# Graph message-passing layer: three one-hot tiles per eight halves, one aggregation bank, biases filled by ScalarE

## Chip, cores and metric

One core of one Trainium2 chip runs the whole program. The metric is device time in microseconds, median over runs of one program. Engines are named as in the profile: PE (TensorE), DVE (VectorE), ACT (ScalarE), POOL (GpSimd), SP (SyncE, which here only issues DMAs).

## The reference

```python
# x: 3125 x 128, src/dst: 103125 edges sorted by dst, distances: 103125
row, col = src, dst
radial = exp(coeff * (distances[:, None] - offsets[None, :]) ** 2)      # 50 Gaussians
h = silu(concat([x[row], x[col], radial]) @ Wm1 + bm1)
h = silu(h @ Wm2 + bm2)
messages = h @ Wm3 + bm3
out = segment_sum(messages, col, num_segments=3125)
u = silu(concat([x, out]) @ Wu1 + bu1) @ Wu2 + bu2
u = silu(u @ Wi1 + bi1) @ Wi2 + bi2
return layernorm(x + u)
```

## The kernel before

**Split of the first layer.** `Wm1` has a part for the source node, one for the destination node and one for the radial features. Ahead of the edges PE computes `P = x Wm1a` and `Q = x Wm1b` for all nodes; P goes to the DRAM table `p_rows` and Q to `q_rows`. For each edge only row `src` of P is then needed.

**Halves and turns.** The edges are cut into 101 groups of 1024, and each group into two halves of 512 (four tiles of 128): 202 halves. Eight halves make a turn; half k of a turn uses slot k. Halves 0 to 7 are written out, then 24 turns follow in loops, then the last two halves (200, and 201, which holds only 213 edges, so two tiles). The first 19 turns (i loop) are called plain turns here; the last 5 (n loop) are update turns: they also carry a part of the update of nodes whose edges are all done.

**A half, on each engine.** The function `step` of each engine is one half `h`; the engines run them in order and meet through semaphores.
- POOL gathers rows of `p_rows` by indirect DMA, one instruction for each tile of 128 edges (L547), eight halves ahead, into `rows[:, k]`.
- PE `first_layer(h)` transposes the gathered tiles into a PSUM bank (L704) and adds the product of `left` (destination table and radial weights) with `feat` (L709). `second_layer(h-1)`: a 3-row product puts bias `bm2` into the bank `l2_ps` (L727), then four tiles of h1 times `w2half` (L730). `sum_over_dst(h-2)` sums h2 over destinations by one-hot matrices `hot` into a window of 64 nodes (L744), and at each second half of a group a product counts edges (L750). `window_product(g)` multiplies a group's window by `w3u` (L773).
- ACT: tanh of the first layer (L970), Square and Exp of half h+2 for the Gaussians (L923, L929), tanh of the second layer of half h-1 (L980).
- DVE: h1 (L1279), the copy of eight-halves-ahead indices (`take_index`, L1182), h2 (L1295), at even halves `take_sums` (L1206, L1208) and `hot_edges` (L1187), at odd ones `add_window` (L1216) and `count_hot` (L1194). Both window functions first read the group's first node into registers.

**One-hot tiles.** In half k = 1 of every plain turn two of the four tiles are not gathered. Their P rows come from a product with one-hot matrices instead: DVE builds `src_hot` by comparing a broadcast row of source indices `src_b` with node numbers (L1259, five instructions for each of five parts, in the halves k = 3 to 7), and PE multiplies the table P, split into `p_high` and `p_low`, by it (L721, ten products for each part, in the halves k = 4 to 7 and 0), accumulating in `bank[7]`. The next turn's half 1 uses `bank[7]` as its first-layer bank. POOL thus issues 30 gathers in a plain turn. In update turns there is no one-hot product: `bank[7]` belongs to the update's products (`update_b`, L784, in k = 2; `update_c`, L794, in k = 5), and POOL issues 32 gathers.

```python
def hot_tile(h, k, n):
    return loops(h) and k == HOT_HALF and n is None
```

**Banks.** PSUM has eight banks: 0 and 1 first layer, 2 and 3 second layer, 4 and 5 the sums of even and odd groups (`agg_ps[s]`), 6 a constant, 7 as above.

**Start.** PE transposes x, makes P and then Q; DVE copies P, ACT copies Q to SBUF; SP stores them, in program order with the other DMAs of its queue. Each group's first node (`base`) is stored as 101 separate 4-byte elements to `base_row` and loaded back as a row. ACT later copies P into `p_high`, waits for the first distances and relative indices (`near`), computes the Gaussians of two halves, and then adds `bu1` for seven chunks of the node update (L915), each after a product of PE (L658). The node update's x is centered by DVE in four pieces (L1173 to L1177).

**End.** After the last half the remaining node blocks are updated (`late_run`) and stored.

Of the kernel before, what the change touches and what calls it, by code (L numbers as in the profile page):

```python
# [39 lines left out]
I32 = mybir.dt.int32  # L40
ALU = mybir.AluOpType
# [3 lines left out]
P = 128  # L45
# [12 lines left out]
HOT_TILES = 2  # L58
# [3 lines left out]
def gnn_kernel(nc, x, src, dst, dist, Wm1, bm1, Wm2, bm2, Wm3, bm3, Wu1, bu1, Wu2, bu2, Wi1, bi1,  # L62
# [25 lines left out]
    with ExitStack() as ctx:  # L88
# [10 lines left out]
        base_row = nc.dram_tensor("base_row", (1, G), I32).ap()  # L99
# [27 lines left out]
        b2_row = sb("b2_row", [1, D])  # L127
        b2_part = sb("b2_part", [1, 3, D], BF16)
# [34 lines left out]
        base_i = sb("base_i", [P, 1], I32)  # L163
# [72 lines left out]
        base_stored = sem("base_stored")  # L236
        base_loaded = sem("base_loaded")
# [19 lines left out]
        l2_done = sem("l2_done")  # L257
        tanh2_done = sem("tanh2_done")
# [51 lines left out]
        early_run = (pieces[0:EARLY], early_up, bank[7:8], bank[7:8])  # L310
# [47 lines left out]
        def hot_tile(h, k, n):  # L358

            return loops(h) and k == HOT_HALF and n is None  # L360

        def pre_bank(h, k, n):

            return bank[7] if hot_tile(h, k, n) else pre_ps[k % 2]
# [28 lines left out]
        def _(sp):  # L393
# [11 lines left out]
            sp.dma_start(b2_row[:, :], row_of(bm2)).then_inc(b2_loaded, 16)  # L405
            sp.wait_ge(zeros_set, 1)
# [39 lines left out]
            for g in range(2):  # L446
                load_rel(g, g)
            sp.wait_ge(b2_loaded, 17)
# [3 lines left out]
            for c in range(NCH):  # L452
                store_rows(c, q_done, q_out, q_rows, q_stored)
            sp.wait_ge(src_done, 1)
            sp.dma_start(src_rows, src_f[0:GROWS, :]).then_inc(src_stored, 16)
            sp.wait_ge(base_loaded, 16)
# [72 lines left out]
        def _(pool):  # L529
# [9 lines left out]
            def gather(h, s, table=p_rows, tiles=HT):  # L539
# [6 lines left out]
                for j in range(tiles):  # L546
# [10 lines left out]
            with pool.If(is_fast(pool) > 0):  # L557
                with pool.Fori(0, LOOPS - EARLY) as i:
                    for k in range(SLOTS):
                        gather(i * SLOTS + (8 + k), k, tiles=HT - HOT_TILES if k == HOT_HALF else HT)  # L560
                with pool.Fori(0, EARLY) as n:
                    for k in range(SLOTS):
                        gather(n * SLOTS + (FIRST_EARLY + k), k)
                gather(H - 2, (H - 2) % SLOTS)
                gather(H - 1, (H - 1) % SLOTS, tiles=LASTT)
# [16 lines left out]
        def _(pe):  # L582
# [35 lines left out]
            for c in range(NCH):  # L618
# [4 lines left out]
                if c == 2:  # L623
# [3 lines left out]
                    nc.tensor.matmul(bank[4][:, 0:1], ones_f[0:G, :], wide[0:G, 0:1], start=True, stop=True).then_inc(wide_ps, 1)  # L627
            pe.wait_ge(src_done, 1)
            turn_table(src_f, src_ps, src_col_done)
            pe.wait_ge(w1b_loaded, 16)  # L630
            pe.wait_ge(base_done, 1)
            for c in range(NCH):
                times_x(c, w1b, bank[4:6], q_ps, q_done)
# [5 lines left out]
            def turn_weights():  # L639
                pe.wait_ge(weights_loaded, 16 * 16)  # L640
# [42 lines left out]
            def first_layer(h, g2, g4, k, chunk_n):  # L683
# [5 lines left out]
                ps = pre_bank(h, k, chunk_n)  # L689
                if early(h):  # L690
                    nc.tensor.matmul(ps[:, :], w1a[:, :], xg[:, h, :], start=True, stop=True)  # L691
                else:

                    tiles = n // TILE
                    if hot_tile(h, k, chunk_n):
                        tiles = HT - HOT_TILES
                    before = g4 * (16 * HT)
                    if hot_tile(h, k, chunk_n):
                        before = g4 * (16 * (HT - HOT_TILES)) + 16 * HOT_TILES
                    elif k == HOT_HALF and later(h, SLOTS):  # L700
                        before = g4 * (16 * HT) - 16 * HOT_TILES * (LOOPS - EARLY)
                    pe.wait_ge(gathered[k], before + 16 * tiles)
                    for j in range(tiles):
                        nc.tensor.matmul(ps[:, j * TILE:(j + 1) * TILE], rows[:, k, j, :], ident[:, :], is_transpose=True,  # L704
                                         start=j == 0 and not hot_tile(h, k, chunk_n), stop=True, skip_group_check=True)
# [6 lines left out]
            def sum_hot(r, part):  # L712
# [13 lines left out]
            def second_tiles(k, tiles):  # L726
                nc.tensor.matmul(l2_ps[k][:, 0:tiles * D], ones_bf[0:3, :],  # L727
                                 b2_rhs[:, 0:tiles, :].rearrange("p t d -> p (t d)"), start=True, stop=True)
# [723 lines left out]
```

## Time and profile before

| | us |
|---|---|
| median of 3 runs | 1012.68 (1011.88 to 1013.32) |
| time of the profiled execution | 1013.98 |
| its span, first to last instruction | 1011.9 |
| PE busy / DVE / ACT / POOL | 936.5 / 711.6 / 527.5 / 739.8 |
| halves 8 to 159 (19 plain turns), by the start of h1 on DVE | 90.10 to 786.02 |
| halves 160 to 199 (5 update turns) | 786.02 to 986.31 |
| mean granted clock of PE, share of 2.4 GHz | 0.967 |

A busy PE is an engine with an instruction in flight: matmuls overlap, so their start-to-start distance is what one costs, not its duration. POOL's gathers stand with 0.95 us each and some 0.30 us of issue in front of each.

### The profile page before, as it was taken

The page shows a single profiled execution, that of the slowest core. Times are in us where ns is not written, and L with a number is a line of the kernel's source. Part 1 is how long each engine was busy: PE and PEld are TensorE (multiplying, and loading weights), DVE is VectorE, ACT ScalarE, POOL GpSimd, SP SyncE. Part 2 cuts the span into 40 slices and gives each one's busy share as a digit, 9 for nine tenths or more (in the row PEclk, how much of TensorE's full clock was granted, in tenths as well). Part 3 has the DMA queues.
Part 4 walks back from the last instruction along what each step waited for, and adds up shares of the span by engine and source line. Part 5 has one row for each costly group of instructions (what it writes and reads, how often), then busy time and mean ns, then how long its engine had stood idle before and what let it go on. Part 6 is the DMA issues. An engine that isn't in the chain of part 4 may idle for free.

```text
span 1011.9 us, 22235 instructions
## 1 busy us (share of the span) xinstructions
PE 936.5 (93%) x6132; PEld 712.2 (70%) x6132; DVE 711.6 (70%) x1738; ACT 527.5 (52%) x882; POOL 739.8 (73%) x784
## 2 busy tenths in 40 slices
PE   6599999999999999999999999999999888888885
PEld 5467777877777787687687777677677555666563
DVE  5668877787787787678678677678677555555555
ACT  2565555555555555455555455455455554655554
POOL 6477777777777777777777777777777777777772
PEclk8799999999999999999999999999999999989996
DMA  9744444344444434434434434443443333434322
GB/s 201 191 118 114 113 119 107 102 115 116 118 112 116 110 99 116 116 94 116 116 94 116 116 101 111 114 109 104 113 111 104 103 102 102 109 95 110 92 71 65
DMA packets 67544, 112.59 MB, mean 111 GB/s; under 512 B 20241, under 2 KB 43298, under 8 KB 67526
## 3 DMA queue, kind: packets, MB, share of 16 engines
q1 hardware_dynamic: 37894, 58.95, 21.1%
q0 software_dynamic: 24576, 50.38, 20.3%
q10 hardware_dynamic: 5056, 3.04, 1.5%
q8 instruction: 8, 0.13, 0.1%
q14 instruction: 10, 0.08, 0.0%
HBM read 106.51 MB, written 5.79 MB: 111 GB/s over the span
## 4 chain that ended last, share of the span: by engine, by line
PE 38%; POOL 38%; issue 14%; DMA 4%; DVE 2%; ACT 1%; POOLq 1%; DVEq 0%; SPq 0%; ACTq 0%
POOL rows L547 38%; PE bank L730 9%; PE bank L709 8%; PE bank L744 7%; PE bank L721 6%; PE bank L704 4%; PE bank L727 3%; DMA rows<-p_rows,index 1%; DMA base_row<-base_i 1%; DMA feat<-in_dst_dram 1%; PE bank L773 1%; DMA near<-rel_rows 1%; PE bank L658 1%; DVE src_hot L1259 0%; PE bank L691 0%
## 5 line engine op out<-in xcount | busy, mean ns | idle before, releaser
L547 POOL DMA_INDIRECT rows<-p_rows,index x752 | 717.4, 954 | 241.2 <-issue 217.7
L970 ACT ACTIVATE th<-bank 128x512 f32<-128x512 f32 x202 | 120.5, 596 | 388.2 <-PE bank L709 388.2
L1279 DVE SCALAR_TENSOR_TENSOR h<-th,bank 128x512 f32<-128x512 f32 x202 | 138.3, 685 | 164.7 <-ACT th L970 162.6
L730 PE MATMUL bank<-w2half,h 128*128 128x128 f32 x1612 | 238.0, 291 | 0.0
L730 PEld LDWEIGHTS bank<-w2half,h 128*128 128x128 f32 x1612 | 199.4, 194 | 47.6 <-issue 47.4
L709 PE MATMUL bank<-feat,left 128*128 128x512 f32 x404 | 213.9, 612 | 0.0
L744 PE MATMUL bank<-hot,h 128*128 128x64 f32 x1612 | 208.5, 272 | 0.0
L744 PEld LDWEIGHTS bank<-hot,h 128*128 128x128 f32 x1612 | 197.1, 193 | 0.1
L1295 DVE SCALAR_TENSOR_TENSOR h<-th,bank 128x512 f32<-128x512 f32 x202 | 137.5, 681 | 69.4 <-ACT th L980 62.2
L1259 DVE TENSOR_SCALAR src_hot<-src_b,node 128x256 fp32r<-128x256 f32 x500 | 157.6, 379 | 0.0
L704 PE MATMUL bank<-ident,rows 128*128 128x128 f32 x752 | 118.7, 279 | 41.6 <-DMA rows<-p_rows,index 41.5
L980 ACT ACTIVATE th<-bank 128x512 f32<-128x512 f32 x202 | 120.4, 596 | 53.6 <-PE bank L730 51.7
L923 ACT ACTIVATE feat<-near,offset 128x512 f32<-128x512 f32 x202 | 144.0, 713 | 5.7 <-DMA near<-rel_rows 5.7
L929 ACT ACTIVATE feat<-feat,rate 128x512 f32<-128x512 f32 x202 | 144.1, 713 | 0.1
L721 PE MATMUL bank<-src_hot,p_high 128*128 128x256 f32 x495 | 130.7, 300 | 0.2 <-DVE src_hot L1259 0.2
L727 PEld LDWEIGHTS bank<-b_rhs,ones_bf 3*128 3x128 bf16 x202 | 18.4, 91 | 155.3 <-issue 153.1
L721 PE MATMUL bank<-src_hot,p_low 128*128 128x256 f32 x495 | 122.6, 282 | 0.0
L704 PEld LDWEIGHTS bank<-ident,rows 128*128 128x128 f32 x752 | 84.4, 143 | 50.1 <-issue 42.5
L1194 DVE TENSOR_REDUCE hot_count<-hot 128x64 f32<-128x512 f32 x101 | 104.4, 1033 | 0.0
L721 PEld LDWEIGHTS bank<-src_hot,p_low 128*128 128x128 f32 x495 | 94.8, 191 | 0.0
L721 PEld LDWEIGHTS bank<-src_hot,p_high 128*128 128x128 f32 x495 | 94.2, 190 | 0.3 <-issue 0.3
L727 PE MATMUL bank<-b_rhs,ones_bf 3*128 3x512 bf16 x202 | 79.6, 394 | 0.0
(152 smaller groups left out, 569.3 us busy)
## 6 DMA issues: line engine op xcount, KB each, us to landing
near<-rel_rows SPq DMA_DIRECT2D x101, 256.0 KB
near<-in_edge_weight_dram SPq DMA_DIRECT2D x100, 200.0 KB
rows<-p_rows,index POOLq DMA_INDIRECT x752
left<-q_rows SPq DMA_DIRECT2D x101, 32.0 KB
src_b<-src_rows ACTq DMA_DIRECT2D x20, 128.0 KB
p_rows<-p_out SPq DMA_DIRECT2D x6, 256.0 KB, 4.1
q_rows<-q_out SPq DMA_DIRECT2D x6, 256.0 KB, 4.1
out_dram<-p_out SPq DMA_DIRECT2D x5, 256.0 KB, 2.3
```

What stands on the lines that cost most here:

```text
L547: nc.gpsimd.indirect_dma_start(rows[:, s, j, :], None, table, bass.IndirectOffsetOnAxis(ap=index[:, s, j:j + 1], axis=0)).then_inc(gathere ...
L704: nc.tensor.matmul(ps[:, j * TILE:(j + 1) * TILE], rows[:, k, j, :], ident[:, :], is_transpose=True, start=j == 0 and not hot_tile(h, k, c ...
L709: nc.tensor.matmul(ps[:, 0:n], left[:, s, :], feat[:, s, at:at + n], start=False, stop=True, skip_group_check=True).then_inc(pre_done, 1)
L721: mm = nc.tensor.matmul(bank[7][:, HALF - HOT_COLS:HALF], table[:, part * PART + b, :], src_hot[:, part % 2, b, :], start=part == 0 and b ...
L727: nc.tensor.matmul(l2_ps[k][:, 0:tiles * D], ones_bf[0:3, :], b2_rhs[:, 0:tiles, :].rearrange("p t d -> p (t d)"), start=True, stop=True)
L730: mm = nc.tensor.matmul(l2_ps[k][:, j * D:(j + 1) * D], h1[:, k, j * TILE:(j + 1) * TILE], w2half[:, :], start=False, stop=True, skip_grou ...
L744: return nc.tensor.matmul(agg_ps[s][:, 0:WIN], h2_tile, hot[:, s, t, :], start=t == 0, stop=True, skip_group_check=True)
L923: nc.scalar.activation(feat[:, s, at:at + HALF], near[:, s, at:at + HALF], ACT.Square, bias=offset[:, :]).then_inc(square_done, 1)
L929: nc.scalar.activation(feat[:, s, at:at + HALF], feat[:, s, at:at + HALF], ACT.Exp, scale=rate[:, :])\
L1259: m = nc.vector.tensor_scalar(src_hot[:, part % 2, b, :], src_b[:, :], node[:, part * PART + b:part * PART + b + 1], None, ALU.is_equal)
L1279: nc.vector.scalar_tensor_tensor(out=h1[:, k % 2, 0:size], in0=th1[:, k % 2, 0:size], scalar=1.0, in1=pre_bank(h, k, n)[:, 0:size], op0=AL ...
L1295: nc.vector.scalar_tensor_tensor(out=h2[:, (k - 1) % 2, 0:size], in0=th2[:, (k - 1) % 2, 0:size], scalar=1.0, in1=l2_ps[(k - 1) % 2][:, 0: ...
```

## The change

- `HOT_TILES` 2 becomes 3: POOL skips the first three tiles of half k = 1, in all 24 turns, and the last half (201) gathers nothing. 29 gathers in every turn. `src_hot` and its products are 384 columns wide.
- One aggregation bank (`bank[4]`) for all groups; `bank[5]` goes to the update's early products; `bank[7]` stays with the one-hot products throughout.
- With one bank, `take_sums` of a group moves from two halves after it to the odd half right after its last sum, behind `count_hot`; `add_window` moves to the even half, behind h2; `window_product` moves to even halves.
- `bm2` is no longer put into `l2_ps` by a PE product, except for halves 0 and 1: ACT copies a broadcast `b2_all` into the bank in `step(h)`, after h2 of half h-2 was read, and PE accumulates onto it.
- At the start: `base` is turned by a PE product instead of through DRAM; stores of P go ahead without a wait; `rel_rows` is stored after them; Q is stored ahead of `b2_rhs`; ACT does the seven chunks with `bu1` ahead of the first Gaussians; the copies of P to `p_high` move into the halves 0 to 4; a quarter of the centering moves forward.

```diff
-HOT_TILES = 2
+HOT_TILES = 3
-        pre_ps, l2_ps, agg_ps = bank[0:2], bank[2:4], bank[4:6]
+        pre_ps, l2_ps, agg_ps = bank[0:2], bank[2:4], bank[4]
-        early_run = (pieces[0:EARLY], early_up, bank[7:8], bank[7:8])
+        early_run = (pieces[0:EARLY], early_up, bank[5:6], bank[5:6])
-            return loops(h) and k == HOT_HALF and n is None
+            return k == HOT_HALF and (loops(h) or h == H - 1)
...
@@ SP
             for c in range(NCH):
                 store_rows(c, p_done, p_out, p_rows, p_stored)
-                if c == 1:
-                    sp.wait_ge(base_done, 1)
-                    sp.dma_start(base_row.rearrange("a g -> g a"), base_i[0:G, :]).then_inc(base_stored, 16)
-                    sp.wait_ge(rel_done, 1)
-                    sp.dma_start(rel_rows, dst_f[0:GROWS, :]).then_inc(rel_stored, 16)
-                if c == 3:
-                    sp.wait_ge(base_stored, 16)
-                    sp.dma_start(base_sb[:, :], base_row).then_inc(base_loaded, 16)
+            sp.wait_ge(rel_done, 1)
+            sp.dma_start(rel_rows, dst_f[0:GROWS, :]).then_inc(rel_stored, 16)
...
@@ PE
-                nc.tensor.matmul(l2_ps[k][:, 0:tiles * D], ones_bf[0:3, :],
-                                 b2_rhs[:, 0:tiles, :].rearrange("p t d -> p (t d)"), start=True, stop=True)
+                if not filled:
+                    nc.tensor.matmul(l2_ps[k][:, 0:tiles * D], ones_bf[0:3, :],
+                                     b2_rhs[:, 0:tiles, :].rearrange("p t d -> p (t d)"), start=True, stop=True)
...
                 if later(h, 2):
-                    pe.wait_ge(h2_ready, h - 1)
-                second_tiles(k % 2, half_edges(h) // TILE).then_inc(l2_done, 1)
+                    pe.wait_ge(b2_filled, h - 1)
+                second_tiles(k % 2, half_edges(h) // TILE, later(h, 2)).then_inc(l2_done, 1)
...
-                    if later(g, 2):
-                        pe.wait_ge(z_added, g * 2 - 2)
+                    if later(g, 1):
+                        pe.wait_ge(z_added, g * 2 - 1)
+                elif later(g, 1):
+                    pe.wait_ge(z_added, g * 2)
...
-                if k % 2 == 1 and later(h, 5):
+                if k % 2 == 0 and later(h, 4):
                     window_product(g - 2, (k // 2) % 2)
...
-                if n is None and k >= SLOTS - HOT_PARTS + 1 and (loops(h) or h < SLOTS):
+                if k >= SLOTS - HOT_PARTS + 1 and (loops(h) or h < SLOTS):
                     sum_hot(g4, k - (SLOTS - HOT_PARTS + 1))
-                if n is None and k == 0 and loops(h):
+                if k == 0 and (loops(h) or h == H - 2):
                     sum_hot(g4 - 1, HOT_PARTS - 1)
...
@@ ACT, in step, behind the Exp of half h + 2
+                if later(h, 2) and (loops(h) or h < H):
+                    act.wait_ge(h2_ready, h - 1)
+                    nc.scalar.activation(l2_ps[k % 2][:, :].rearrange("p (t d) -> p t d", d=D),
+                                         b2_all[:, :].rearrange("p (a d) -> p a d", a=1).broadcast_to([P, HT, D]),
+                                         ACT.Copy).then_inc(b2_filled, 1)
...
@@ DVE, in step
-                    if later(g, 2):
-                        dve.wait_ge(seg_done, h - 2)
-                        take_sums(g - 2, s)
...
-                if k % 2 == 1 and later(g, 2):
-                    add_window(g - 2, s)
+                if k % 2 == 0 and later(g, 2):
+                    b = group_base(g - 2)
+                    dve.wait_ge(seg_done, h - 1)
+                    add_window(g - 2, s, b)
                 if k % 2 == 1 and (loops(g) or g < G):
                     dve.wait_ge(hot_ready, g + 1)
                     count_hot(s).then_inc(count_ready, 1)
+                if k % 2 == 1 and later(g, 1):
+                    b = group_base(g - 1)
+                    dve.wait_ge(seg_done, h - 1)
+                    take_sums(g - 1, 1 - s, b)
```

How DVE's order moves in a plain turn, from the end of half k = 3 (its `src_hot` part 0) into half k = 4. Before:

```order
L1295 SCALAR_TENSOR_TENSOR h<-th,bank 128x512
L1200 TENSOR_LOAD base_sb
L1200 ISA x2
L1214 REGISTER_ALU
L1216 ISA
L1216 TENSOR_TENSOR z<-z,bank 128x64
L1301 REGISTER_ALU
L1194 TENSOR_REDUCE hot_count<-hot 128x64
L1253 ISA
L1255 REGISTER_ALU
L1259 TENSOR_SCALAR src_hot<-src_b,node 128x256 x5
```

And now:

```order
L1297 SCALAR_TENSOR_TENSOR h<-th,bank 128x512
L1305 REGISTER_ALU
L1199 TENSOR_REDUCE hot_count<-hot 128x64
L1205 ISA
L1205 TENSOR_LOAD base_sb
L1205 ISA x2
L1210 REGISTER_ALU
L1211 COPY win_sum<-bank 128x64
L1213 ISA
L1213 SCALAR_TENSOR_TENSOR z<-bank,b3u,z 128x64
L1258 ISA
L1260 REGISTER_ALU
L1264 TENSOR_SCALAR src_hot<-src_b,node 128x384 x5
```

The window addition left this half, the two instructions of `take_sums` came in between the count and the five `src_hot` instructions, which grew by half.

DVE in half k = 4 of an update turn (h2 of half k = 3 is the first row; the `xg` row is the update's second silu, for which PE's `update_c` in half 5 waits). Before:

```order
L1187 TENSOR_TENSOR hot<-bank,rel_col 128x512
L1295 SCALAR_TENSOR_TENSOR h<-th,bank 128x512
L1228 SCALAR_TENSOR_TENSOR xg<-xg 128x512
L1276 REGISTER_ALU
L1279 SCALAR_TENSOR_TENSOR h<-th,bank 128x512
```

And now:

```order
L1297 SCALAR_TENSOR_TENSOR h<-th,bank 128x512
L1205 TENSOR_LOAD base_sb
L1205 ISA x2
L1219 REGISTER_ALU
L1221 ISA
L1221 TENSOR_TENSOR z<-z,bank 128x64
L1264 TENSOR_SCALAR src_hot<-src_b,node 128x384 x5
L1233 SCALAR_TENSOR_TENSOR xg<-xg 128x512
```

The silu now stands behind the window addition and five `src_hot` instructions.

SP's queue at the start, from the first store of P. Before:

```order
L429 DMA p_rows<-p_out 128x4x128 x2
L436 DMA base_row<-base_i 101x1
L438 DMA rel_rows<-dst_f 112x1024
L429 DMA p_rows<-p_out 128x4x128 x2
L441 DMA base_sb<-base_row 1x101
L429 DMA p_rows<-p_out 128x4x128 x2
L429 DMA p_rows<-p_out 128x128
L419 DMA near<-in_edge_weight_dram 50x1024 x2
L423 DMA near<-rel_rows 64x1024 x2
```

And now:

```order
L431 DMA p_rows<-p_out 128x4x128 x6
L431 DMA p_rows<-p_out 128x128
L437 DMA rel_rows<-dst_f 112x1024
L421 DMA near<-in_edge_weight_dram 50x1024 x2
L425 DMA near<-rel_rows 64x1024 x2
L431 DMA q_rows<-q_out 128x4x128 x6
```

The store and the reload of the 101 elements are gone, and the seven stores of P stand in a row.

## Rows read from the trace of the kernel before

**Rows 1.** Stretches: start:end, us, busy PE, PEld, DVE, ACT, POOL, PEclk, DMA share, GB/s.

```profile
240.00:280.00 40.00, 40.00 (x277) 31.14 (x277) 30.99 (x76) 22.66 (x38) 30.26 (x32) 1.00 0.44 116
...
640.00:680.00 40.00, 38.01 (x254) 29.07 (x252) 28.03 (x71) 19.84 (x34) 30.24 (x32) 0.96 0.41 106
...
840.00:880.00 40.00, 33.54 (x206) 23.79 (x205) 22.67 (x48) 21.35 (x36) 30.24 (x33) 0.96 0.39 101
```

**Rows 2.** POOL's timeline, one gather: start us, us, engine, line, instruction, count, idle before.

```profile
369.30 0.95 POOL L547 DMA_INDIRECT rows<-p_rows,index  x1 [0.30 <-issue]
```

**Rows 3.** DVE's timeline: h1 of halves 8, 160 and 200.

```profile
90.10 0.69 DVE L1279 SCALAR_TENSOR_TENSOR h<-th,bank 128x512 f32<-128x512 f32 x1 [0.40 <-ACT th L970]
...
786.02 0.69 DVE L1279 SCALAR_TENSOR_TENSOR h<-th,bank 128x512 f32<-128x512 f32 x1 [0.32 <-ACT th L970]
...
986.31 0.69 DVE L1279 SCALAR_TENSOR_TENSOR h<-th,bank 128x512 f32<-128x512 f32 x1 [1.00 <-ACT th L970]
```

**Rows 4.** PE's timeline in one plain turn, from half 1 to the next half 1.

```profile
234.62 0.38 PE L704 MATMUL bank<-ident,rows 128*128 128x128 f32 x2
...
247.00 0.39 PE L727 MATMUL bank<-b_rhs,ones_bf 3*128 3x512 bf16 x1
247.31 1.16 PE L730 MATMUL bank<-w2half,h 128*128 128x128 f32 x8
...
249.12 0.36 PE L721 MATMUL bank<-src_hot,p_high 128*128 128x256 f32 x1
...
250.40 0.60 PE L704 MATMUL bank<-ident,rows 128*128 128x128 f32 x4
250.84 1.02 PE L709 MATMUL bank<-feat,left 128*128 128x512 f32 x2
...
270.13 0.38 PE L704 MATMUL bank<-ident,rows 128*128 128x128 f32 x2
```

**Rows 5.** DVE's timeline in half 3 of the same turn.

```profile
245.31 0.69 DVE L1295 SCALAR_TENSOR_TENSOR h<-th,bank 128x512 f32<-128x512 f32 x1 [0.39 <-issue]
...
246.29 1.02 DVE L1194 TENSOR_REDUCE hot_count<-hot 128x64 f32<-128x512 f32 x1
247.22 1.58 DVE L1259 TENSOR_SCALAR src_hot<-src_b,node 128x256 fp32r<-128x256 f32 x5
```

**Rows 6.** DVE groups by line and shape: count, busy us, mean ns of one, idle before.

```profile
L1259 DVE TENSOR_SCALAR src_hot<-src_b,node 128x256 fp32r<-128x256 f32 x500 | 157.6, 379 | 0.0
...
L1119 DVE TENSOR_SCALAR dst_f<-dst_f,base 101x1024 f32<-101x1024 f32 x1 | 0.7, 745 | 0.0
```

**Rows 7.** ACT's timeline in half 3 of that turn.

```profile
243.27 0.60 ACT L970 ACTIVATE th<-bank 128x512 f32<-128x512 f32 x1 [0.94 <-PE bank L709]
...
245.17 0.71 ACT L929 ACTIVATE feat<-feat,rate 128x512 f32<-128x512 f32 x1
```

**Rows 8.** PE's timeline in an update turn: half 5's update product.

```profile
849.30 1.05 PE L794 MATMUL bank<-wi2c,xg 128*128 128x128 f32 x8
```

**Rows 9.** PE's timeline at the first wait for a gather.

```profile
421.81 0.71 PE L704 MATMUL bank<-ident,rows 128*128 128x128 f32 x4 [2.15 <-DMA rows<-p_rows,index]
422.31 1.92 PE L709 MATMUL bank<-feat,left 128*128 128x512 f32 x2
```

**Rows 10.** SP's timeline at the start.

```profile
32.52 0.24 SPq L441 DMA_DIRECT2D base_sb<-base_row  x1
32.80 1.66 SPq L429 DMA_DIRECT2D p_rows<-p_out  x3
```

**Rows 11.** POOL's, ACT's and PE's timelines at the start.

```profile
38.60 0.95 POOL L547 DMA_INDIRECT rows<-p_rows,index  x1 [12.15 <-DMA p_rows<-p_out]
...
41.49 0.72 ACT L923 ACTIVATE feat<-near,offset 128x512 f32<-128x512 f32 x1 [5.70 <-DMA near<-rel_rows]
...
45.94 2.07 PE L658 MATMUL bank<-xt,wu1a 128*128 128x512 f32 x2 [11.16 <-ACT z L915]
...
55.69 1.02 PE L709 MATMUL bank<-feat,left 128*128 128x512 f32 x2
```

More of the change, by code:

```diff
@@ L447, in _ @@
                 load_rel(g, g)
+            for c in range(NCH):
+                store_rows(c, q_done, q_out, q_rows, q_stored)
             sp.wait_ge(b2_loaded, 17)
@@ L538, in _, with gather @@
             nc.gpsimd.memset(ones_f[:, :], 1.0).then_inc(pool_const, 1)
-            def gather(h, s, table=p_rows, tiles=HT):
+            def gather(h, s, table=p_rows, first=0):
                 if early(h):
@@ L545, in gather @@
                 pool.sem_inc(index_seen, 1)
-                for j in range(tiles):
+                for j in range(first, HT):
                     nc.gpsimd.indirect_dma_start(
@@ L557, in _ @@
             with pool.If(is_fast(pool) > 0):
-                with pool.Fori(0, LOOPS - EARLY) as i:
+                with pool.Fori(0, LOOPS) as i:
                     for k in range(SLOTS):
[L560 to L563, printed above, removed]
+                        gather(i * SLOTS + (8 + k), k, first=HOT_TILES if k == HOT_HALF else 0)
                 gather(H - 2, (H - 2) % SLOTS)
-                gather(H - 1, (H - 1) % SLOTS, tiles=LASTT)
                 pool.wait_ge(early_up["rstd_done"], 1)
@@ L627, in _ @@
                     nc.tensor.matmul(bank[4][:, 0:1], ones_f[0:G, :], wide[0:G, 0:1], start=True, stop=True).then_inc(wide_ps, 1)
+            pe.wait_ge(base_done, 1)
+            nc.tensor.matmul(bank[5][0:1, 0:G], base[0:G, 1:2], ident[0:G, 0:G], start=True, stop=True)\
+                .then_inc(base_ps, 1)
             pe.wait_ge(src_done, 1)
@@ L692, in first_layer @@
                 else:
[L694 to L698, printed above, removed]
-                        before = g4 * (16 * (HT - HOT_TILES)) + 16 * HOT_TILES
[L700 to L703, printed above, removed]
+                    first = HOT_TILES if hot_tile(h, k) else 0
+                    if hot_tile(h, k):
+                        before = g4 * (16 * (HT - HOT_TILES)) + 16 * HOT_TILES
+                    else:
+                        before = g4 * (16 * HT)
+                    if n == HALF:
+                        pe.wait_ge(gathered[k], before + 16 * (HT - first))
+                    for j in range(first, n // TILE):
                         nc.tensor.matmul(ps[:, j * TILE:(j + 1) * TILE], rows[:, k, j, :], ident[:, :], is_transpose=True,
-                                         start=j == 0 and not hot_tile(h, k, chunk_n), stop=True, skip_group_check=True)
+                                         start=j == 0 and not hot_tile(h, k), stop=True, skip_group_check=True)
                 pe.wait_ge(radial_ready, h + 1)
@@ L905, in _ @@
                     .then_inc(q_done, 1)
-            act.wait_ge(p_done, NCH)
-            for c in range(NCH):
-                bs = chunk_blocks[c]
-                nc.scalar.activation(p_high[:, bs.start:bs.stop, :], p_out[:, bs.start:bs.stop, :], ACT.Copy).then_inc(high_done, 1)
             def add_bu1(c):
@@ L969, in step @@
                         act.wait_ge(h1_ready, h - 1)
-                    nc.scalar.activation(th1[:, k % 2, 0:size], pre_bank(h, k, n)[:, 0:size], ACT.Tanh, scale=0.5)\
+                    nc.scalar.activation(th1[:, k % 2, 0:size], pre_bank(h, k)[:, 0:size], ACT.Tanh, scale=0.5)\
                         .then_inc(tanh1_done, 1)
@@ L1103, in _ @@
                 .then_inc(wide_done, 1)
-            def copy_p(c):
-                bs = chunk_blocks[c]
-                dve.wait_ge(p_ps, c + 1)
-                nc.vector.tensor_copy(p_out[:, bs.start:bs.stop, :],
-                                      bank[2 + c % 2][:, 0:len(bs) * D].rearrange("p (b d) -> p b d", d=D)).then_inc(p_done, 1)
-            for c in range(2):
-                copy_p(c)
             dve.wait_ge(wide_ps, 1)
@@ L1317, in _ @@
             center_wi2()
-            for n in range(4):
+            for n in range(1, 4):
                 center_x(NB * n // 4, NB * (n + 1) // 4)
```

140 lines of the change are left out of this document (78 added, 62 removed).

## The prediction

> **What bounds the kernel now.** I read the stretches first [rows 1]. At 240 us PE is busy all of 40 us, at 640 us 38.0, in the update turns 33.5. POOL shows 30.2 in all three, which looks like slack and is none: a gather is 0.95 us behind 0.30 us of issue [rows 2], 1.25 us each, so 32 in 40 us is POOL without a pause. Both engines are within a few per cent of the limit.
>
> Then the length of a turn. On PE it is 270.13 - 234.62 = 35.51 us [rows 4] where PE never waits. On POOL, 30 x 1.25 = 37.5 us. POOL starts with a lead of some 30 us: its first gather from P is at 38.60 [rows 11], sixteen of them end at about 59.6, and PE needs the next one's half at 90.10 [rows 3]. It loses 2.0 a turn; PE first waits for a gather at 421 us [rows 9], in the ninth turn of the loop. From there each second turn has such a wait, with the granted clock at half behind it: the first-layer pair takes 1.92 us there [rows 9] against 1.02 [rows 4]. The 19 plain turns take 786.02 - 90.10 = 695.9 us, 36.6 each, the 5 update turns 200.3, 40.05 each [rows 3], which is POOL's 32 x 1.25 = 40.0.
>
> The start has one long wait of each engine [rows 10, 11]: SP issues the last three stores of P only at 32.80, behind the reload of 101 elements at 32.52, which waits for their store; POOL waits 12.15 us for these stores; ACT waits 5.70 us for `near`, with the seven bias additions behind it, for which PE waits 11.16. The first layer of half 0 runs at 55.69.
>
> **The change, part by part** (us for a turn; sum against the profiled execution's 1013.98, which is 1.3 over the median of the runs).
>
> *POOL.* 29 gathers in every turn: 29 x 1.25 = 36.3. Its lead of 30, some 8 of which a gather needs to be made and land, covers 22: over 24 turns POOL holds PE up only if a turn of PE is shorter than 36.3 - 22/24 = 35.4. So what counts from here on is PE's own turn.
>
> *PE, removed.* The bias product: 247.31 - 247.00 = 0.31 [rows 4], eight halves: -2.5. One transposed tile: four take 0.44 (250.84 - 250.40), so -0.1.
>
> *PE, added.* Ten one-hot products of 256 columns take 250.40 - 249.12 = 1.28 [rows 4], 0.12 each. With 384 columns, 128 columns more at 2.4 GHz are 0.053: 50 x 0.053 = +2.7. Bounds: 0.05 (columns alone) and 0.06 (everything grows by half), 2.5 to 3.0. I take 2.7: 35.51 - 2.6 + 2.7 = 35.6 of work.
>
> *DVE, wider `src_hot`.* 256 columns last 379 ns, 1024 columns of the same kind of operation 745 [rows 6]: 0.48 ns a column, so +0.06 us an instruction, +0.33 a part, +1.6 a turn. The other bound is that it grows by half, 0.13 an instruction and 0.66 a part. I take 0.33, since 1024 columns in 745 ns exclude the other slope. DVE goes from 30.99 of 40 us [rows 1], 27.5 a turn, to 29.1 of 36.
>
> *The wait that this makes.* PE wants part 0 in half 4. In the turn shown that was at 249.12, and DVE had it ready at 247.22 + 1.58 = 248.80 [rows 4, 5]: 0.3 to spare. Now PE is there 2 x 0.31 earlier, 248.50, and DVE 0.33 later, 249.13 (`take_sums`, three tenths, takes the room that the window addition and its register loads leave between 245.31 and 246.29). The wait is up to 0.6; a part of it is lost elsewhere anyway, so I take 0.5. Parts 1 to 4 each have a PE half of 5.2 us (0.46 + 0.96 + 1.0 + 0.9 + 1.8) against a DVE half of about 5, and I count nothing. **A plain turn: 36.1**, bounds 35.6 and 36.4. 19 x 36.1 = 686: -10.
>
> *ACT fills the bank.* Four operations a half become five, 0.6 more: of 4.5 us about 3.3 are used. In halves 1 to 3, which have no one-hot products on PE, the fill must be ready 3.2 us after the first layer's end; tanh starts there at 243.27, Exp at 245.17 [rows 7] and 0.3 earlier now, the fill at 245.5, ending 246.2 where PE wants it at 246.4. Nothing, with 0.2 as cover.
>
> *One aggregation bank.* PE's window product waits for `take_sums` of the half before. DVE: h2 at 245.31 [rows 5], count 0.6 behind it, `take_sums` 0.9 behind that, done at 247.3; PE wants the bank at 247.5. Nothing, with 0.2 as cover, in halves 2 and 4; in 6 and 0 PE's one-hot products lie between.
>
> *Update turns.* PE's 35.6 and the two update products: one of 1.05 [rows 8] and one like a first-layer pair, 1.02 [rows 4], less overlap 1.9: 37.5. `update_c` in half 5 needs the silu that DVE now does behind part 1: DVE in half 4 after 249.1: h1 0.6, index 0.1, `hot` 0.6, h2 0.6, window 0.6, `src_hot` 1.9, silu 0.6, so 254.1; PE has ended its first layer at 249.2 + 1.8 + 1.4 = 252.4. A wait of 1.7, and the 0.5 of part 0: 39.7. A gap of that length drops the clock in some turns (2.15 did [rows 9]), at up to 1.8; I take 0.4 on the mean. **40.1**, bounds 39 and 41.5: five turns are 0 against 200.3.
>
> *First eight halves.* Five parts 0.53 longer, six bias products less, -1.9, and DVE's split of P next to part 0, 1.0: +1.8 (0 to 3).
>
> *Start.* The element store and reload go: the last store of P is issued at about 25.5 rather than 34.5, so POOL starts near 30 and `near` can land near 35. ACT's seven additions start when Q is copied, about 32.5, at PE's 0.9 each: 39.5; Square and Exp of two halves (0.7 each) 42.3, two bank copies 43.4. SP: seven stores of Q (0.75 each), `b2_rhs` 2.0, `src_rows` 0.8, register loads 3.3, the first Q window issued at 43.5, landing near 45. Half 0 at 45 rather than 55.69 [rows 11]: -10.5 (-4 to -12).
>
> *End.* Part 4 of the last turn ahead of the last halves, 1.8, less the last half's two transposes: +1.5.
>
> **Sum:** -10 + 0 + 1.8 - 10.5 + 1.5 = -17.2. 1013.98 - 17.2 = 996.8, less the 1.3: **995.5 us**.
>
> **A rule against the change.** The gathers show 1.25 us each with one-hot work on DVE and without: POOL is busy 30.24 of 40 us at 640 us and 30.24 at 840 us [rows 1]. So wider DVE instructions cost POOL nothing in my sum. The Trainium skill, "SBUF — State Buffer", "Who interferes with whom", says that a VectorE operation in a 2-port mode and GpSimd lock each other out of a shared port pair; by that rule wider `src_hot` would delay gathers. The trace doesn't show it for this pair; it is rival D.
>
> **Rivals.**
> - *A, everything covered (0.15).* No wait for part 0 or `update_c` and all of the start: plain turns at 35.6 (-19.5), update turns 39 (-5), start -12: 983. For: the covers are of the size of my reading error. Against: DVE's order is fixed, and the silu clearly stands behind part 1.
> - *B, the start is held by something else (0.13).* The queue to DRAM stays backed up and only 2 us are gained: 1004. For: I see when SP issues a transfer, not what keeps its queue. Against: SP's wait is on the elements alone, and everything late at the start hangs on it [rows 10, 11].
> - *C, the single bank becomes a chain (0.07): slower.* Sums, take, product and addition of a group now follow each other through one bank, four times a turn, with 0.2 us to spare in two of them. If each handover waited 0.3 it would be 96 x 0.3 = 29 over the sum: 1024. It is slower than before from 0.2 a handover on. Against: the cover exists in each case by the rows.
> - *D, port lock (0.01).* Each part of `src_hot` holds POOL for its 1.9 us: 36.3 + 9.6 = 45.9 a turn, 24 x 46 from 60 us on, above 1150. The turns before, 30 gathers in 37.5 us with 8 us of `src_hot`, speak against it.
> - *E, the change doesn't do what it says.* If the last half or the update turns still gathered four tiles in half 1, POOL would be at 40 in them: 5 turns of 40, as now. That is inside my range; the order of instructions shows 29, so no chance of its own.
>
> **How the numbers follow.** My forecast has 0.64 and its own range is 989 to 1003. 984 to 1008 takes in A nearly, B and the upper bounds of the turns, and leaves C, D and the far ends out. A measurement tells 0.2%, 2 us, from no change: faster 0.89, same 0.03, slower 0.08 (C and D).
>
> **What would show it.** Right: POOL waits now and then for DVE's index, PE never for a gather; 36.1 between h1 of half k of one plain turn and the next; a wait of about 0.5 ahead of part 0 and of 1.7 ahead of `update_c`; half 0 near 45. Wrong: waits of PE at the window product (C), at the bank's fill, or gaps in the gathers' 1.25 (D); a plain turn outside 35.6 to 36.4; a start later than 50.

## The result and the profile after

The changed kernel takes **980.32 us** (median of 4 runs, 978.84 to 981.42) where the kernel before takes 1012.28 in the runs beside it: 0.9683 of it, 95% interval 0.9663 to 0.9702. It is faster, by nearly twice what I forecast, and below the low end of my range. The profiled execution took 981.39 us, its span is 979.5.

The stretches, as in [rows 1] (columns as there):

```profile
240.00:280.00 40.00, 39.66 (x272) 34.55 (x270) 32.82 (x82) 25.15 (x45) 30.25 (x33) 1.00 0.40 111
640.00:680.00 40.00, 39.58 (x271) 34.49 (x270) 32.87 (x83) 25.15 (x45) 30.55 (x32) 1.00 0.45 116
840.00:880.00 40.00, 38.62 (x258) 32.68 (x257) 30.44 (x75) 25.32 (x46) 30.55 (x32) 1.00 0.41 107
```

PE now works 39.6 and 38.6 of 40 us where it had 38.0 and 33.5. DVE's timeline, h1 of halves 0, 8, 160 and 200 (the last three answer to [rows 3]):

```profile
48.75 0.69 DVE L1284 SCALAR_TENSOR_TENSOR h<-th,bank 128x512 f32<-128x512 f32 x1 [3.71 <-ACT th L962]
...
83.04 0.69 DVE L1284 SCALAR_TENSOR_TENSOR h<-th,bank 128x512 f32<-128x512 f32 x1 [0.25 <-ACT th L962]
...
761.90 0.69 DVE L1284 SCALAR_TENSOR_TENSOR h<-th,bank 128x512 f32<-128x512 f32 x1 [0.29 <-ACT th L962]
...
951.93 0.68 DVE L1284 SCALAR_TENSOR_TENSOR h<-th,bank 128x512 f32<-128x512 f32 x1
```

They split the 32.4 us between the two spans (1011.9 and 979.5). "Before" is from the same rows of the other trace; there h1 of half 0 starts at 57.46.

| stretch | before | after | difference | predicted |
|---|---|---|---|---|
| to h1 of half 0 | 57.46 | 48.75 | -8.7 | -10.5 |
| halves 0 to 7 | 32.6 | 34.3 | +1.7 | +1.8 |
| 19 plain turns | 695.9 | 678.9 | -17.1 | -10 |
| 5 update turns | 200.3 | 190.0 | -10.3 | 0 |
| behind h1 of half 200 | 25.6 | 27.6 | +2.0 | +1.5 |

Nearly all that was missed lies in the turns; the start gained 1.8 us less than forecast. Sixteen of the 19 plain turns take 34.8 to 35.8 us (34.85 is usual), three take 39.4 to 39.8. PE's list of waits (us in total, times, longest) says which:

```profile
PE bank L698 <- DMA rows<-p_rows,index: 13.4, 10, 3.4
PE bank L595 <- DMA xn<-in_x_dram: 9.8, 3, 4.2
PE bank L715 <- DVE src_hot L1264: 6.7, 19, 1.1
PE bank L791 <- DVE xg L1233: 5.3, 5, 1.1
```

In the kernel before, the first row had 37 waits and 41.5 us. Three long ones are left; the first, in PE's timeline:

```profile
514.31 0.63 PE L698 MATMUL bank<-ident,rows 128*128 128x128 f32 x4 [3.41 <-DMA rows<-p_rows,index]
514.77 1.22 PE L703 MATMUL bank<-feat,left 128*128 128x512 f32 x2
```

Behind this wait of PE the granted clock falls from 2.4 GHz to half (1.2 GHz) at 515.5, within the pair, which takes 1.22 us for 1.02, and it is back at 2.4 GHz by 520. That turn takes 39.4 us, 4.6 more than usual, for a wait of 3.4.

The third row is the wait for part 0, 0.26 in a usual turn, the fourth `update_c`'s. PE's timeline at part 0, over the second layer of a half without one-hot products (L703 first layer, L725 second, L770 window product), and at `update_c`:

```profile
238.24 0.45 PE L715 MATMUL bank<-src_hot,p_high 128*128 128x384 f32 x1 [0.26 <-DVE src_hot L1264]
...
245.43 1.02 PE L703 MATMUL bank<-feat,left 128*128 128x512 f32 x2
246.29 1.05 PE L725 MATMUL bank<-w2half,h 128*128 128x128 f32 x8
247.18 0.33 PE L770 MATMUL bank<-win_sum,w3u 128*128 128x64 f32 x2
...
782.87 1.16 PE L791 MATMUL bank<-wi2c,xg 128*128 128x128 f32 x8 [0.92 <-DVE xg L1233]
```

From the first-layer pair over the second layer to the next product it is now 0.86 + 0.89 = 1.75 us.

POOL's side: the gathers between 100 and 750 us, grouped by line (count, busy us, mean ns of one, idle before), in the kernel before:

```profile
L547 POOL DMA_INDIRECT rows<-p_rows,index x519 | 492.6, 949 | 158.3 <-issue 150.1 <-DVE index L1182 8.2
```

and now:

```profile
L543 POOL DMA_INDIRECT rows<-p_rows,index x513 | 493.9, 963 | 156.3 <-issue 145.7 <-DVE index L1187 10.7
```

Busy and idle over the count give a period: (492.6 + 158.3) / 519 = 1.254 us before and (493.9 + 156.3) / 513 = 1.267 now. The gathers have become slower. Taken one by one, the 182 gathers that overlap a `src_hot` comparison last 0.996 us on the mean, the 330 others 0.942. POOL needs 36.8 us for the 29 of a turn (36.4 at the period of before) against PE's 34.85, so it loses its lead and PE waits.

### The profile page after: what moved, and what is told of

It is laid out like the page before. It is cut to its first block, busy times and chain, and to the rows that moved or that the text cites. A ratio compares the mean times of both kernels' runs of the same rounds, so it can differ in the third digit from the quotient of the medians.

```text
span 979.5 us, 22842 instructions
## 1 busy us (share of the span) xinstructions
PE 926.9 (95%) x6158; PEld 795.4 (81%) x6158; DVE 762.4 (78%) x1863; ACT 604.0 (62%) x1080; POOL 715.2 (73%) x748
## 4 chain that ended last, share of the span: by engine, by line
PE 48%; POOL 26%; issue 12%; DVE 6%; DMA 3%; ACT 2%; DVEq 1%; POOLq 0%; SPq 0%; ACTq 0%
POOL rows L543 26%; PE bank L715 13%; PE bank L703 9%; PE bank L725 8%; PE bank L739 8%; PE bank L698 4%; DVE src_hot L1264 3%; DMA rows<-p_rows,index 2%; DMA xn<-in_x_dram 1%; PE bank L770 1%; DVEq L1205 1%; ACT th L972 1%; ACT feat L915 1%; PE bank L791 1%; PE bank L781 1%
## 5 line engine op out<-in xcount | busy, mean ns | idle before, releaser
L543 POOL DMA_INDIRECT rows<-p_rows,index x716 | 692.6, 967 | 220.4 <-issue 205.7
L725 PEld LDWEIGHTS bank<-w2half,h 128*128 128x128 f32 x1612 | 209.4, 193 | 102.7 <-issue 101.3
L715 PE MATMUL bank<-src_hot,p_high 128*128 128x384 f32 x625 | 221.3, 354 | 6.8 <-DVE src_hot L1264 6.7
L1264 DVE TENSOR_SCALAR src_hot<-src_b,node 128x384 fp32r<-128x384 f32 x625 | 224.8, 424 | 0.0
L725 PE MATMUL bank<-w2half,h 128*128 128x128 f32 x1612 | 217.2, 278 | 0.4 <-ACT bank L978 0.4
L715 PE MATMUL bank<-src_hot,p_low 128*128 128x384 f32 x625 | 210.9, 337 | 0.0
L739 PE MATMUL bank<-hot,h 128*128 128x64 f32 x1612 | 209.4, 273 | 0.5 <-DVE z L1221 0.5
L703 PE MATMUL bank<-feat,left 128*128 128x512 f32 x404 | 209.2, 600 | 0.0
L739 PEld LDWEIGHTS bank<-hot,h 128*128 128x128 f32 x1612 | 198.0, 193 | 0.7 <-issue 0.7
L698 PE MATMUL bank<-ident,rows 128*128 128x128 f32 x716 | 112.8, 276 | 13.7 <-DMA rows<-p_rows,index 13.4
L715 PEld LDWEIGHTS bank<-src_hot,p_high 128*128 128x128 f32 x625 | 117.7, 188 | 9.6 <-DVE src_hot L1264 7.5
L978 ACT ACTIVATE bank<-b_all 128x512 f32<-128x512 f32 x200 | 119.8, 599 | 0.0
L715 PEld LDWEIGHTS bank<-src_hot,p_low 128*128 128x128 f32 x625 | 117.8, 188 | 0.0
L698 PEld LDWEIGHTS bank<-ident,rows 128*128 128x128 f32 x716 | 85.1, 142 | 22.4 <-issue 18.8
L1192 DVE TENSOR_TENSOR hot<-bank,rel_col 128x512 f32<-128x512 f32 x101 | 68.9, 682 | 0.0
```

The costliest lines, as they stand in the source:

```text
L543: nc.gpsimd.indirect_dma_start(rows[:, s, j, :], None, table, bass.IndirectOffsetOnAxis(ap=index[:, s, j:j + 1], axis=0)).then_inc(gathere ...
L703: nc.tensor.matmul(ps[:, 0:n], left[:, s, :], feat[:, s, at:at + n], start=False, stop=True, skip_group_check=True).then_inc(pre_done, 1)
L715: mm = nc.tensor.matmul(bank[7][:, 0:HOT_COLS], table[:, part * PART + b, :], src_hot[:, part % 2, b, :], start=part == 0 and b == 0 and t ...
L725: mm = nc.tensor.matmul(l2_ps[k][:, j * D:(j + 1) * D], h1[:, k, j * TILE:(j + 1) * TILE], w2half[:, :], start=False, stop=True, skip_grou ...
L739: return nc.tensor.matmul(agg_ps[:, 0:WIN], h2_tile, hot[:, s, t, :], start=t == 0, stop=True, skip_group_check=True)
L1264: m = nc.vector.tensor_scalar(src_hot[:, part % 2, b, :], src_b[:, :], node[:, part * PART + b:part * PART + b + 1], None, ALU.is_equal)
```

## The experiments

Two questions: what is a bias product worth (I had 0.31 us a half), and what slows the gathers? And each remaining part of the change on its own. "Turn" is the distance of h1 of half k from one plain turn to the next where no gather is late. The diffs are shortened or condensed. The kernel before took 1012.3 us beside the changed kernel and 1013.3 to 1015.1 beside the experiments, so a difference of 1 or 2 us between two medians says little; ratios are against the kernel before, run alongside.

**x1: only the fill, in the kernel before.**

```diff
+ ACT, step(h): Copy b2_all -> l2_ps[h % 2]
- PE: 3-row product of b2_rhs
```

> The kernel before with one part of the change alone: ACT fills the bank with the bias and PE's bias product goes (halves 2 to 201). Theory A, the product costs its 0.31 us: the plain turns in which PE doesn't wait last 35.51 - 2.5 = 33.0. Theory B, it also costs its neighbours some 0.15: 31.5 to 31.9. Either way POOL's 30 gathers a turn (37.5 us) bound the kernel from the fourth turn or so, so the time hardly moves: 1006 to 1012.

1010.81 us (1009.26 to 1012.42, 10 runs), ratio 0.9974 (0.9961 to 0.9987). DVE's timeline, h1 of half 8 and of half 32:

```profile
89.51 0.69 DVE L1288 SCALAR_TENSOR_TENSOR h<-th,bank 128x512 f32<-128x512 f32 x1
...
184.82 0.69 DVE L1288 SCALAR_TENSOR_TENSOR h<-th,bank 128x512 f32<-128x512 f32 x1
```

Three turns in 95.31 us: 31.77 each, against 35.51. A product was worth 3.74 / 8 = 0.47 us, theory B. Nearly nothing of it reaches the end, since POOL sets 37.5 a turn with 30 gathers:

```profile
PE bank L707 <- DMA rows<-p_rows,index: 102.1, 56, 3.8
```

**x2: the product again in the changed kernel, no fill.**

```diff
-second_tiles(k % 2, half_edges(h) // TILE, later(h, 2))
+second_tiles(k % 2, half_edges(h) // TILE)
```

> The changed kernel with PE's bias product back and without ACT's fill. Theory A: a plain turn grows from 34.85 by 2.5 to 37.3, time about 1022. Theory B: by 3.6 to 4.1, to 38.5 to 39.0, time about 1050. ACT's idle time falls by nothing on the path in either.

1047.17 us (1045.47 to 1047.49), ratio 1.0325 (1.0303 to 1.0347): without the fill the rest of the change is slower than the kernel before. The turn is 38.26, a little under theory B's 38.5 and far above A's 37.3. PE's timeline:

```profile
240.87 1.02 PE L703 MATMUL bank<-feat,left 128*128 128x512 f32 x2
241.83 0.39 PE L722 MATMUL bank<-b_rhs,ones_bf 3*128 3x512 bf16 x1
242.14 1.16 PE L725 MATMUL bank<-w2half,h 128*128 128x128 f32 x8
243.14 0.33 PE L739 MATMUL bank<-hot,h 128*128 128x64 f32 x2
```

0.96 + 0.31 + 1.00 = 2.27, where the same way without it is 1.75 (the next product is L739 here and L770 there; the medians from 100 to 400 us are 2.27 and 1.75 with either): it costs 0.52 here, of which its own distance shows 0.31. The pair ahead of it and the eight products behind it each take 0.1 longer.

**x9 and x11: the same product with 128 and with 64 rows,** all but three of them zero.

```diff
-b2_rhs = sb("b2_rhs", [3, HT, D], BF16)
+b2_rhs = sb("b2_rhs", [P, HT, D], BF16)
-ones_bf[0:3, :]
+ones_bf[:, :]
```

> As x2_product_back, the bias product with 128 rows (125 of zeros) in place of 3. If the cost beside the product comes of its three rows (another height of the array than its neighbours'), a plain turn falls to that of theory A, 37.3. If it comes of one more product that all others wait behind, it stays as in x2_product_back within 0.1.

> The changed kernel with the bias put in by PE again, as a product of 64 rows (61 of them zero), where 3 rows gave plain turns of 38.26 us on PE and 128 rows 35.97. Theory A (any height below the 128 rows of its neighbours costs the switch): as with 3 rows, 0.10 us more from the first-layer pair to the bias product and 0.31 to the second layer, plain turns 38.2 to 38.4, 1043 to 1050 us. Theory B (only a height of 32 or less does): 0.21 us from the bias product to the second layer, plain turns 35.9 to 36.2, 990 to 995 us.

128 rows: **992.16 us** (991.42 to 993.53), ratio 0.9792 (0.9772 to 0.9813), turn 35.97. 64 rows: 1047.09 (1045.86 to 1048.01), ratio 1.0335 (1.0319 to 1.0351), turn 38.28, as with three. PE's timeline with 128 rows:

```profile
240.29 1.02 PE L703 MATMUL bank<-feat,left 128*128 128x512 f32 x2
241.16 0.38 PE L722 MATMUL bank<-b_rhs,ones_bf 128*128 128x512 bf16 x1
241.37 1.05 PE L725 MATMUL bank<-w2half,h 128*128 128x128 f32 x8
242.26 0.33 PE L770 MATMUL bank<-win_sum,w3u 128*128 128x64 f32 x2
```

0.87 + 0.21 + 0.89 = 1.97, so 0.22, and the neighbours keep theirs. (By the turns it is 0.17: 35.97 less 34.59, the 34.85 without a bias product less 0.26 of waiting for part 0, over 8.) The product's duration, 0.38 against 0.39, hides all of this. With 64 rows:

```profile
245.34 1.02 PE L703 MATMUL bank<-feat,left 128*128 128x512 f32 x2
246.30 0.39 PE L722 MATMUL bank<-b_rhs,ones_bf 64*128 64x512 bf16 x1
246.62 1.16 PE L725 MATMUL bank<-w2half,h 128*128 128x128 f32 x8
247.61 0.33 PE L770 MATMUL bank<-win_sum,w3u 128*128 128x64 f32 x2
```

0.96 + 0.32 + 0.99 = 2.27 again, theory A of x11. In x9 the turn fell below the 37.3 that I expected from a product without a cost beside it, as a product of 128 rows costs 0.2 and not 0.31. The height of the product thus makes 55 us of x2's time (1047.17 - 992.16): 43 in the plain turns (38.26 - 35.97 = 2.29 each), 9.5 in the update turns, the rest at both ends. The Trainium skill, "TensorEngine Tiling (Array Packing)", "Key Properties", says that changing the tiling mode drains the engine; its "Available Configurations" list modes of 128, 64 and 32 rows. That both heights below 128 cost their neighbours time agrees with it; the drain itself is not seen in a trace.

**x3: two one-hot tiles instead of three.**

```diff
-HOT_TILES = 3
+HOT_TILES = 2
```

> The changed kernel with two one-hot tiles instead of three (30 gathers in all 24 turns, products and src_hot 256 columns wide). If the third tile is worth its gather: PE's own turn falls to 32.1, but POOL needs 37.5 and bounds from the sixth turn, with waits and half clock behind them: time 984 to 990. If PE bounds all the same: 955 to 965.

993.33 us (991.99 to 993.75), ratio 0.9793 (0.9778 to 0.9808), above my expectation. The first turns are 31.75, 31.90 and 31.83, on the mean 31.83 where x1 has 31.77: the single bank and the moved steps cost a plain turn nothing that shows. From the fifth turn on POOL sets 37.5, and PE waits 66.9 us for gathers in all. The gathers are fast again:

```profile
L543 POOL DMA_INDIRECT rows<-p_rows,index x521 | 493.1, 947 | 158.8 <-issue 153.0 <-DVE index L1187 5.8
```

The third tile is worth 11 to 13 us (by the ratios, and by the medians).

**x5: one-hot products only in the plain turns.**

```diff
+return loops(h) and k == HOT_HALF and n is None
```

> The changed kernel, with one-hot products only in the 19 plain turns, as before: 32 gathers in update turns, two in the last half. If the update turns gain from fewer gathers: they go back from 38.0 to about 40.0, +10, the end -1 or so: about 990. If the gain in them came of PE's shorter work alone: within 3 of 980.

988.67 us (987.73 to 990.85), ratio 0.9757 (0.9742 to 0.9772). The update turns take 200.2 again, POOL's 40.0, and the one-hot products in the five update turns and for the last half are worth 8.4 us.

**x6: first nodes through DRAM and SP's old order.**

```diff
+if c == 1: sp.dma_start(base_row, base_i); sp.dma_start(rel_rows, dst_f)
+if c == 3: wait; sp.dma_start(base_sb, base_row)
```

> The changed kernel with each group's first node again stored as 101 elements and reloaded, and the stores in the order of before. If the start's gain is in that: half 0's first layer back by 5 to 9 us, POOL's first gather from P at 38 or so, time 986 to 990. If it is in ACT's order (bias additions first): within 2 of 980.

992.43 us (992.0 to 994.9), ratio 0.9796 (0.9781 to 0.9811), above the 990 that I expected at most: the way of the first nodes and the order at the start are worth 12. POOL's waits for P's stores, in x6 and then in the changed kernel:

```profile
POOL rows L552 <- DMA p_rows<-p_out: 12.3, 1, 12.3
```

```profile
POOL rows L543 <- DMA p_rows<-p_out: 2.5, 1, 2.5
```

Half 0 starts 5.9 us later (54.69), and the plain turns take 5.1 more (683.9): POOL's first gather from P is at 39.46 rather than 28.90, so its lead is smaller and PE waits more (18.8 us for gathers rather than 13.4). A later start is paid twice.

**x4: the second silu ahead of `src_hot`** on DVE in half 4 of an update turn.

```diff
+if n is not None and k == 4: second_silu(early_run, n)
 if k >= SLOTS - HOT_PARTS ...: hot_src(...)
-if n is not None and k == 4: second_silu(early_run, n)
```

> The changed kernel, the update's second silu ahead of src_hot part 1 on DVE. If update_c's wait (1.1 us in each of five update turns) is on the path: -4 to -5.5, about 975.5. If something behind it binds instead (POOL's lead, part 1 being late by 0.6): 0 to -3.

974.45 us (973.17 to 976.82), ratio 0.9614 (0.9598 to 0.963). `update_c` no longer waits:

```profile
782.34 1.05 PE L791 MATMUL bank<-wi2c,xg 128*128 128x128 f32 x8
```

and four of the five update turns take 36.6 to 36.8 rather than 38.0. The gain, 5.9 us, is that of the first case.

**x7: one of the five comparisons of each part** in the loops (the other blocks of `src_hot` keep old values).

```diff
-for b in range(PART):
+for b in range(1 if loops(h) else PART):
```

> The changed kernel, but in the 24 turns DVE builds only one of five one-hot blocks for each part (the other four keep the values of the first eight halves, so most gathered rows of those tiles are not the right ones). PE's work is the same. If src_hot is what lengthens the gathers: gathers' mean from 967 back to 945 ns, 1.25 us apart; wait for part 0 gone (34.85 to 34.5 a turn), wait of update_c gone; time 958 to 966. If the gathers are longer for another reason (more transfers at once): mean stays at 965 or more, and PE still waits for gathers in some turns.

964.51 us (962.51 to 964.82), ratio 0.9509 (0.9487 to 0.953). The gathers' mean is 947 ns, the turn 34.33, four of the update turns 36.0 to 36.2. Four of five comparisons thus cost 16 us, by the wait for part 0, by `update_c`'s, and through POOL. PE still waits 13.2 us for gathers, since its own turn has become shorter too.

**x10: `src_hot` compared from PSUM**, on x4. ACT copies the row of indices into bank 5, which is free in plain turns.

```diff
+ACT, k == 2: Copy src_b -> bank[5][:, 0:384]
-tensor_scalar(src_hot[:, part % 2, b, :], src_b[:, :], ...)
+tensor_scalar(src_hot[:, part % 2, b, :], bank[5][:, 0:384], ...)
```

> The changed kernel with the silu ahead of src_hot, as in the run before, and in the 19 plain turns src_hot compares a copy of the source indices in PSUM (ACT copies them into bank 5 in half 2) instead of the row in SBUF. Theory A (DVE's wide comparisons from SBUF hold POOL's gathers up): the gathers fall from 964 ns mean between 100 and 750 us to 944 to 948 and their period from 1.268 us to 1.251, 36.3 us for 29, and PE's two or three waits for gathers come later or once less. src_hot itself gets slower, by at most 0.1 us an instruction, so the wait for part 0 (0.3 us now) grows by up to 0.5 us a turn: plain turns 34.9 to 35.4 where no gather is late, 968 to 980 us in all. Theory B (what lengthens the gathers is DVE's writes or the length of its instructions alone): mean 964 ns or more and a period of 1.27 or more, waits for gathers as in the changed kernel, and the time 974 to 990.

975.36 us (973.77 to 977.95), ratio 0.9634 (0.9619 to 0.9649). POOL's timeline beside a part, in the changed kernel, where DVE compares from 245.25 to 246.99 (five instructions, 1.74 us):

```profile
244.46 0.94 POOL L543 DMA_INDIRECT rows<-p_rows,index  x1 [0.30 <-issue]
245.71 1.10 POOL L543 DMA_INDIRECT rows<-p_rows,index  x1 [0.30 <-issue]
```

and in x10, where it compares from 244.39 to 247.10:

```profile
244.34 0.94 POOL L544 DMA_INDIRECT rows<-p_rows,index  x1 [0.30 <-issue]
245.58 0.94 POOL L544 DMA_INDIRECT rows<-p_rows,index  x1 [0.30 <-issue]
```

All gathers between 100 and 750 us:

```profile
L544 POOL DMA_INDIRECT rows<-p_rows,index x521 | 491.8, 944 | 158.8 <-issue 141.4 <-DVE index L1191 17.4
```

The lengthening is gone (0.942 us on the mean with and without a comparison beside the gather), and PE's list of waits has no row for gathers. Theory A: the comparisons that read SBUF hold the gathers up. The writes go to SBUF in both kernels, so they alone do not do it; as the comparison from PSUM is also slower, whether the read itself or the faster pace from SBUF does it is not told apart. The time did not fall below x4's because the comparison from PSUM takes far more than the 0.1 us that I allowed (its group by line in the changed kernel and in x10, then PE's wait for it in x10):

```profile
L1264 DVE TENSOR_SCALAR src_hot<-src_b,node 128x384 fp32r<-128x384 f32 x625 | 224.8, 424 | 0.0
```

```profile
L1272 DVE TENSOR_SCALAR src_hot<-bank,node 128x384 fp32r<-128x384 f32 x475 | 257.3, 607 | 0.0
```

```profile
PE bank L716 <- DVE src_hot L1272: 26.9, 26, 1.2
```

607 ns against 424, and PE waits 1.0 us for part 0 in each turn (26.9 over 26): 35.77, above the 35.4 that I had as a bound. POOL is not the limit there: it loses 0.5 us a turn, and its lead covers that.

**x12: part 0 from SBUF, parts 1 to 4 from PSUM.**

```diff
-plain = loops(h) and n is None
+plain = loops(h) and n is None and part > 0
```

> The kernel before this one, with part 0 of src_hot, for which PE waited 1.0 to 1.2 us in each turn, compared from SBUF again, and parts 1 to 4 in plain turns from PSUM. Theory A (the gathers are held up only by the comparisons that read SBUF, and parts 1 to 4 have room on DVE): the wait for part 0 is back at 0.25 to 0.35 us and plain turns at 34.9 where no gather is late; gathers at 944 to 952 ns mean, 1.251 to 1.257 a period, 36.3 to 36.4 for 29. POOL then loses 1.5 us a turn and at most the last three or four plain turns have a wait for a gather. 962 to 971 us. Theory B (DVE, now at 2.7 us a part, falls behind PE in parts 2 to 4): waits at later parts in each turn, plain turns of 35.5 or more, 972 us or more.

**967.78 us** (966.11 to 969.83), ratio **0.9542** (0.9528 to 0.9556), below both kernels and the best here with all the work done. The turn is 34.8, as theory A had it, and the gathers' mean 949. PE waits for a gather in each of the last six plain turns, where I expected it in four at most, but only three waits are over 1 us (2.0, 1.8 and 1.4, the last in the first update turn). PE's waits:

```profile
PE bank L699 <- DMA rows<-p_rows,index: 9.0, 10, 2.0
...
PE bank L716 <- DVE src_hot L1272: 7.5, 21, 1.1
```

## Why the prediction was off

**The step that failed is the removed bias product**, 0.31 us a half. I read the distance from its start to that of the next instruction [rows 4]. That leaves out what it does to both neighbours. Three measurements say 0.46 to 0.52: 0.47 from x1's turns, (38.26 - 34.59) / 8 = 0.46 from x2's (34.59 being the turn less the 0.26 at part 0), 0.52 from the rows of a half. At 0.46 the removal is 1.2 us a turn more than I took. x9 and x11 show why the neighbours are touched: the product has 3 rows and they have 128.

**Plain turns**: forecast 36.1, measured 34.85. 1.2 is the product, 0.24 the wait for part 0 (0.26 for 0.5; its place and cause were right). Three tiles for two (wider products, one transposed tile less) made 34.59 - 31.83 = 2.76 where I had 2.6; 31.83 is the mean of x3's first turns. Nineteen turns of 34.85 are 662, 24 less than forecast. 17 of these came back, as waits for gathers with the half clock behind the long ones. My own condition says so, POOL is the limit below 35.4 a turn, but I had counted it out, as PE stood at 36.1, and named "PE never for a gather" as a sign of being right. So the total is nearer the forecast than the turn is, and that is luck.

**"Wider DVE instructions cost POOL nothing" was wrong.** Two rows of stretches with equal busy time could not show 1%: 1.254 us a gather became 1.267, 29 of them 36.8 us rather than 36.4. Rival D named the right pair of instructions, and a size far too large. It said that a part holds POOL for its 1.9 us; a gather beside a part took 1.00 on the mean and 1.15 at most between 100 and 750 us, instead of 0.94. "SBUF — State Buffer", "Who interferes with whom", in the Trainium skill, says of a VectorE operation in a 2-port mode and GpSimd that whoever issues first has the shared ports for the whole instruction and the other is fully blocked. That the lengthening ends when PSUM is read instead agrees with shared ports; a block over all five comparisons does not show, 0.21 us at most being less than one of them (0.42). What it costs: x4 to x12 is 6.7 us, with the same order.

**Update turns**: forecast 40.1, measured 38.0. The product again, 1.1; `update_c` waits 0.9 to 1.1 where I had 1.7, with the cause that I named (x4); no drop of the granted clock (1.00 from 765 to 951 us), for which I had taken 0.4; and the wait for part 0 is 0.2 shorter. Without `update_c`'s wait the turn is 36.7.

**DVE's `src_hot`**: 424 ns mean against 379 + 61 = 440 forecast; fits. The other bound, growth by half, is 0.19 us an instruction and not the 0.13 in the prediction.

**Start**: POOL's first gather from P is at 28.90 (forecast near 30). PE's first layer of half 0 runs at 46.14 (forecast 45), behind a wait of 3.63 us for ACT at L687. Behind that wait the granted clock is 0.50 from 45 to 47 us, and the pair takes 1.88 us instead of 1.02: with it h1 of half 0 gains 8.7 where I had 10.5. x6 shows that rival B (something else holds the start) was wrong. **First halves and end** came within 0.5.

**Rival A** (all covered) came nearest, for another reason: the covers did not hold, the work was shorter. Its terms also add up to 979.5 and not to the 983 in the prediction (16 below 995.5); that this is within 1 us of the measured time is chance. **Rival C** did not happen: PE waits for the single bank 1.4 us in all at L770, in the last halves only, and x3's first turns are those of x1 within 0.1 on the mean. PE's waits for ACT's fill are 0.4 us in all. **Rival E** neither: 29 gathers in each turn.

One reading of the kernel before was off by one: its first wait for a gather, at 421 us, is in the tenth plain turn (409.8 to 449.3), not the ninth. Nothing hangs on it.

**Left open**: why comparisons of 256 columns lengthen the gathers so little (949 and 947 ns on the mean, in the kernel before and x3) and those of 384 more (963). Beside comparisons of 256 columns a gather lasts 0.956 and 0.950 us on the mean in these two kernels, beside those of 384 columns 0.996.

## What to carry to other kernels

Price an instruction that is to be removed by the way from the instruction ahead of it to the one behind its successor, with and without it: its own duration and distance hide what it does to its neighbours. A matmul of 3 or of 64 rows between full ones of 128 is such a case; filling it with zero rows was worth 55 us here at the cost of one memset, and not needing the product 67. Where two engines are within a few per cent of each other (36.1 and 36.3 us a turn in my forecast), a gain on one is worth only what the other leaves, so the other's period must be known to 1%, and POOL's depended here on what DVE reads.

## What the hardware showed unexpectedly

- A bf16 product of 512 columns costs 0.46 to 0.52 us with 3 rows and 0.17 to 0.22 with 128 between products of 128 rows, at durations of 0.39 and 0.38. 64 rows are as dear as 3 (2.27 us over the three steps with both, 1.97 with 128, 1.75 without the product).
- A gather takes 0.94 us alone, and beside `src_hot` comparisons of 384 columns from SBUF 1.00 on the mean and up to 1.15; beside the same comparisons from PSUM it takes 0.94.
- A comparison of 384 f32 columns takes 424 ns from SBUF and 607 from PSUM.
